# First weight halves made behind the first attention, the first routing divided over four blocks, and a wider schedule of the third normalisation

**Trace summary.** One profiled execution on the slowest core, in us unless ns is written; L12 is line 12 of the kernel. 1 busy time (PEld: TensorE's weight loads), 2 busy tenths in 40 slices (PEclk: granted clock), 3 DMA queues, 4 the chain that ended last, 5 costly groups with the idle time before them and its releaser, 6 DMA issues.

```text
span 1645.8 us, 23602 instructions
## 1 busy us (share of the span) xinstructions
PE 1429.8 (87%) x7864; PEld 1089.2 (66%) x7864; DVE 1066.8 (65%) x2403; ACT 850.2 (52%) x1583; POOL 374.4 (23%) x310
## 2 busy tenths in 40 slices
PE   6799968999987799877889999899899796699975
PEld 5677856888876698765335556565556684588942
DVE  4688866765676577622665766565655556699966
ACT  1466643222212555422987896786785112455575
POOL 1344343222221365411010000000000000266610
PEclk9899989999999899988999999999999899799998
DMA  8433120000000200040000000000000001000001
GB/s 251 156 78 77 31 103 1 1 1 0 0 0 1 76 1 0 9 177 0 1 1 1 1 1 1 1 1 1 1 1 0 1 1 56 0 1 1 0 1 52
DMA packets 33402, 44.60 MB, mean 27 GB/s; under 512 B 11779, under 2 KB 29317, under 8 KB 30758
## 3 DMA queue, kind: packets, MB, share of 16 engines
q1 hardware_dynamic: 33318, 43.51, 8.0%
HBM read 41.41 MB, written 2.10 MB: 26 GB/s over the span
## 4 chain that ended last, share of the span: by engine, by line
PE 42%; issue 27%; DVE 17%; ACT 8%; POOL 5%; DVEq 1%; POOLq 0%; DMA 0%; ACTq 0%; SPq 0%
PE psum L281 8%; PE psum L282 7%; PE psum L283 7%; PE psum L1869 4%; PE psum L1918 4%; POOL f_h_lo L1429 3%; PE psum L1848 3%; PE psum L693 2%; DVE a_sm L779 2%; ACT a_ring L1959 2%; DVE a_sc L823 1%; ACT a_ring L1966 1%; PE psum L711 1%; ACT a_pr L1030 1%; PE psum L1858 1%
## 5 line engine op out<-in xcount | busy, mean ns | idle before, releaser
L1966 ACT ACTIVATE a_ring<-a_fT,a_txt 128x512 f32<-128x512 f32 x306 | 194.2, 712 | 2.8 <-PE psum L1869 2.8
L2149 DVE TENSOR_SCALAR a_ring<-a_fT,a_txt 128x512 f32<-128x512 f32 x310 | 128.8, 482 | 86.0 <-PE psum L1869 85.5
L1959 ACT ACTIVATE a_ring<-a_ring 128x2048 f32<-128x2048 f32 (+1 forms) x80 | 146.8, 1855 | 32.9 <-DVE a_ring L2149 32.6
L1869 PE MATMUL psum<-a_ring,a_wide 128*32 128x512 f32 x1232 | 153.5, 602 | 8.5 <-ACT a_ring L1959 6.5
L1053 POOL TENSOR_TENSOR a_pr<-a_pr,a_rs 128x1232 f32<-128x1232 f32 x48 | 108.0, 2250 | 201.7 <-DVE a_rs L783 201.7
L2015 POOL TENSOR_TENSOR rstd<-ve,mhalf 128x4 f32<-128x4 f32 x12 | 13.0, 1085 | 553.7 <-DVE ve L2104 553.7
L281 PE MATMUL psum<-a_A,a_lnT 128*128 (+2 forms) x288 | 115.9, 402 | 20.8 <-DVE a_lnT_lo L834 20.1
L1918 PE MATMUL psum<-f_wd,m_h 128*128 128x256 f32 x512 | 121.1, 379 | 0.3 <-DVE x L2229 0.2
L936 ACT ACTIVATE a_pT<-psum 128x512 fp32r<-128x512 f32 (+1 forms) x144 | 65.4, 487 | 95.1 <-PE psum L693 94.6
L281 PE MATMUL psum<-a_VO,a_pT 128*128 (+1 forms) x320 | 95.1, 297 | 14.6 <-DVE a_pT_lo L768 12.9
L1918 PEld LDWEIGHTS psum<-f_wd,m_h 128*128 128x128 f32 x512 | 96.8, 189 | 16.4 <-issue 0.6
(11 more groups left out here) (327 smaller groups left out, 3736.8 us busy)
## 6 DMA issues: line engine op xcount, KB each, us to landing
a_fs<-in_fside SPq DMA_DIRECT2D x8, 1232.0 KB, 7.1
a_mk<-in_mask SPq DMA_DIRECT2D x4, 616.0 KB, 9.1
a_wk<-in_a_Wk SPq DMA_DIRECT2D x2, 1024.0 KB, 4.9
a_wv<-in_a_Wv SPq DMA_DIRECT2D x2, 1024.0 KB, 7.3
a_wqT<-in_a_WqT SPq DMA_DIRECT2D x2, 1024.0 KB, 9.3
a_wo<-in_a_Wo SPq DMA_DIRECT2D x2, 1024.0 KB, 11.2
x<-in_x SPq DMA_DIRECT2D x2, 1024.0 KB, 13.7
f_wg<-in_f_wg SPq DMA_DIRECT2D x1, 2048.0 KB, 8.5
```

The source lines that it names most:

```text
L1869: ins = eng.matmul(bank(RHO)[32 * q:32 * q + 32], wide[:, e, 31 - r:63 - r], ring[i % RING][:, q, :], start=k == 0, stop=r == last and e = ...
L1959: eng.activation(to[:, 0:len(ts), :], to[:, 0:len(ts), :], ACT.Tanh).then_inc(tanh_done, 1)
L1966: ins = eng.activation(to[:, q, :], fT[c % 2][:, e, :], ACT.Tanh, bias=txt[:, e, col:col + 1])
L2149: ins = eng.tensor_scalar(ring[i % RING][:, q, :], fT[c % 2][:, e, :], txt[:, e, col:col + 1], None, ALU.add)
```

**Starting point.**

| | us |
|---|---|
| median of 3 runs | 1650.44 (1647.56 to 1653.11) |
| profiled execution | 1647.74 |
| span of the profile | 1645.8 |
| TensorE busy | 1429.8 (87%) |
| VectorE busy | 1066.8 (65%) |
| ScalarE busy | 850.2 (52%) |
| GpSimd busy | 374.4 (23%) |

**Task.**

```python
x = x + _L0_xattn_ref(_layernorm(x), ctx_1024, ctx_1024, fside, mask, ...)
x = x + _L0_ffn_ref(_layernorm(x), ...)      # the first feed-forward
...
def _L0_ffn_ref(x, router_w, correction_bias, gate_w, up_w, down_w, shared_gate_w, shared_up_w, shared_down_w):
    ...
    shared_out = jax.nn.silu(sg) * su @ shared_down_w.T
    topk_idx, w, _scores = _route(xf, router_w, correction_bias)   # sigmoid, top 2 of 4 groups, top 4, weights divided by their sum
    combine = jnp.zeros((S, E)).at[jnp.arange(S)[:, None], topk_idx].add(w)
    h = jax.nn.silu(g) * u
    routed = jnp.einsum('esh,ehc->sc', h * combine.T[:, :, None], down_w)
    return shared_out + routed
...
x = x + _L2_xattn_ref(_layernorm(x), ...)    # tanh(text + feature) . w over 77 texts, softmax, gates
x = x + _L2_ffn_ref(_layernorm(x), ...)      # behind the third normalisation of the middle stage
```

**Change tried.** The upper and lower halves of the first two weight groups are made by ScalarE in the bodies `t` = 18 and 20 of the first attention, and by GpSimd in its bodies 20 and 21, both ahead of the barrier; the upper halves take the place of the attention's folded weights `A` and `A_lo`. The first chunk's routing starts behind its first block and runs 8 steps behind each of the blocks 0 to 3. In the middle stage the third normalisation begins 0.4 earlier in the list, its steps stand 1.1 apart and not 0.5, `up3` begins 1.6 later, and the last two `down3` of a chunk stand earlier behind their products.

```diff
--- before.py
+++ after.py
@@ -314,6 +314,7 @@
         "out_ready",
         "x_added",
         )}
+        first_halves = {}
         attention_tiles = {"tiles": 0, "means": 0, "sc_steps": 0, "split": 0, "shifted": 0}
 
         def attention(L):
@@ -1032,6 +1033,11 @@
                     take_scores(2)
                     for g in range(3):
                         exps(g)
+                    if L.fside and isinstance(t, int) and t in (NT + 2, NT + 4):
+                        eng.wait_ge(weights_loaded, loads_until["f0_"])
+                        eng.wait_ge(s["sc_ready"], 3 * (T0 + NT))
+                        for j in range(first_halves["pieces"]):
+                            first_halves["upper"](eng, (t - NT - 2) // 2, j)
                 pipeline(eng, NT, LEAD, 2, body)
             parts["scalar"].append(act_main)
 
@@ -1071,6 +1077,9 @@
                         if has_before(T, 2):
                             eng.wait_ge(s["sc_steps"], SC0 + NSC * (T - 1))
                         eng.tensor_scalar(mf[i][:].rearrange("p (h k) -> p h k", k=S2), of_tile(mk, T, 0, H, CT), -L.mask_value, 1.0, ALU.mult, ALU.mult).then_inc(s["mask_made"], 1)
+                    if L.fside and isinstance(t, int) and t in (NT + 4, NT + 5):
+                        for j in range(first_halves["pieces"]):
+                            first_halves["lower"](eng, t - NT - 4, j)
                 pipeline(eng, NT, NT if L.fside else LEAD, 2, body)
             parts["gpsimd"].append(pool_main)
             attention_tiles["tiles"] += NT
@@ -1185,11 +1194,12 @@
             wu = W(n + "wu", [P, KT, nf * P]) if gated else None
             wd = W(n + "wd", [P, nf, D])
             R = Region(start, region_end(n))
-            lnT = R(n + "lnT", [P, KT, NC * CN], F32R)
-            lnT_lo = R(n + "lnT_lo", [P, KT, NC * CN], F32R)
             wg_hi = R(n + "wg_hi", [P, KT, nf * P], F32R)
             wu_hi = R(n + "wu_hi", [P, KT, nf * P], F32R) if gated else None
             wd_hi = R(n + "wd_hi", [P, nf, D], F32R)
+            assert R.at <= start + 2 * KT * B * HK * 4
+            lnT = R(n + "lnT", [P, KT, NC * CN], F32R)
+            lnT_lo = R(n + "lnT_lo", [P, KT, NC * CN], F32R)
 
             W_lo = Region(*weights_at[n])
             wg_lo = W_lo(n + "wg_lo", [P, KT, nf * P], F32R)
@@ -1304,12 +1314,9 @@
 
             def act_weights(eng, c):
 
-                if c == 2:
-                    for j in range(PIECES):
-                        upper_part(eng, 1, j)
                 if experts and c == 3:
                     eng.activation(sel_r[:], sel[:], ACT.Copy).then_inc(sel_done, 1)
-            parts["scalar"].append(lambda eng: [upper_part(eng, 0, j) for j in range(PIECES)])
+            first_halves["upper"], first_halves["lower"], first_halves["pieces"] = upper_part, lower_part, PIECES
 
             def dve_weights(eng):
                 if experts:
@@ -1322,11 +1329,6 @@
                 more.first()
             normalise(n, lnx, lnT, lnT_lo, (logits, turn_logits, take_logits, take_turned) if experts else None, dve_weights, act_weights)
 
-            def pool_weights(eng):
-                for k in range(IN_LN):
-                    for j in range(PIECES):
-                        lower_part(eng, k, j)
-            parts["gpsimd"].append(pool_weights)
             if experts:
                 more.then(tl_done, cw_done)
 
@@ -1574,12 +1576,16 @@
 
             def after(self, eng, c, m):
 
-                if m == -1:
-                    if isinstance(c, int) and c == 0:
+                if isinstance(c, int) and c == 0:
+                    if m == -1:
                         eng.wait_ge(self.tl_done, 1)
-                        for _ in self.route(eng, 0):
-                            pass
+                        self.next = self.route(eng, 0)
+                    if 0 <= m < 4:
+                        for _ in range(8):
+                            next(self.next, None)
+                    if m == 3:
                         eng.wait_ge(self.tl_done, NC)
+                if m == (3 if isinstance(c, int) and c == 0 else -1):
                     self.next = self.route(eng, c + 1)
                 if m > 4:
                     for _ in range(5):
@@ -1715,7 +1721,7 @@
             F1_STEP = (1, 1, 3.6, 1.2)
 
             def F3(c):
-                return 40 * (c + 1) + 8
+                return 40 * (c + 1) + 9.6
             for c in range(NC):
                 put_normalise(1, c, F1(c) - (6, 6, 3, 3)[c], 0.5)
                 for m in range(NG1):
@@ -1745,15 +1751,15 @@
                 put(A + 2.9, "dots", c)
                 put(A + 3.9, "gate", c)
                 put(A + 4.2, "apply", c)
-                put_normalise(3, c, A + 5.4, 0.5)
-                put(A + 7.4, "logits", c)
-                put(A + 7.6, "tanh_logits", c)
+                put_normalise(3, c, A + 5.0, 1.1)
+                put(A + 9.2, "logits", c)
+                put(A + 9.4, "tanh_logits", c)
                 for m in range(NG3):
                     at = F3(c) + 2.5 * m
                     put(at, "up3", c, m)
                     put(at + 1.0, "act3", c, m)
                     put(at + 1.3, "mul3", c, m)
-                    put(at + 5.1, "down3", c, m)
+                    put(at + {NG3 - 2: 3.2, NG3 - 1: 1.6}.get(m, 5.1), "down3", c, m)
                     if m % 2:
                         put(at + 6.2, "add3", c, m // 2)
                 put(F3(c) + 0.5, "turn_logits", c)
```

**Outcome.** The kernel now needs 0.68% more time.

| | before | after |
|---|---|---|
| median, us | 1651.34 (6 runs, 1647.56 to 1653.11) | 1663.41 (6 runs, 1657.1 to 1664.51) |
| ratio to before | 1 | 1.0068, 95% interval 1.005 to 1.0087 |
| span of the profile, us | 1645.8 | 1661.6 |
| TensorE busy, us | 1429.8 | 1436.0 |
| VectorE busy, us | 1066.8 | 1066.7 |

The kernel became slower by 0.68%, about 11 us. VectorE did the same work. What grew is waiting, and TensorE's busy time by 6.2 us, at a mean granted clock of 0.942 where it had been 0.951 (as a share of the full 2.4 GHz).

A forecast was written before the change was run, and what follows sets the result against it. It took a chain through a barrier to bound the work around the first feed-forward, and TensorE the middle stage. 1650.4 + 8 (first feed-forward) - 6 (third normalisation) gave about 1652 us, range 1642 to 1662.

The forecast's parts named there:

- a cost of about 8 us in the first feed-forward: First feed-forward: barrier 12.4 us later, less 8 us back in the normalisation, plus 4 us for the routing; about 8 slower.
- the divided routing: First chunk's routing over blocks 0 to 3: starts later and meets GpSimd's subtractions; 0 to 8 us lost, 4 likely.
- the gain of the third normalisation: Middle stage: turns spread over more tanh steps cut TensorE's waits of 17.2 and 10.7 us; 6 us off.
- The barrier: End of first attention: six GpSimd subtractions delay it from 229.4 to 241.9, 12.4 us; normalisation gives 8 us back.

**Why the prediction was wrong.**

It gave 1652 us, 1642 to 1662, a cost of about 8 us in the first feed-forward and a gain of 6 in the middle stage, and held a time within 0.3% of before for likeliest. The kernel took 1663.41 us, 0.68% slower. The main cause is the divided routing, which alone costs 0.53%. Two terms of the sum were off: the divided routing by 4.7 us (4 taken, 8.7 measured alone, a slow restart of TensorE in it) and the gain of the third normalisation by 4.2 (6 taken, 1.8 measured alone).

**The barrier: right.** It was said that GpSimd's six subtractions would hold the barrier 12.4 us and that the normalisation, freed of them, would give 8 back. (The sum is off in its last digit: 227.4 and 14.3 give 241.7 and not 241.9.) The barrier came 11.6 us later, 7.7 came back. With the weight halves moved and nothing else changed, the first up-product came 3.9 us later in the trace and the kernel was 0.24% (0.14 to 0.34) slower.

The Trainium skill says in "SBUF — State Buffer", section "Who interferes with whom", that a VectorE instruction with two SBUF inputs, or a tensor_scalar in a two-port mode, and a GpSimd instruction that reads SBUF shut each other out for a whole instruction. The trace agrees: four tensor_scalar operations of the normalisation went from 7.72 to 1.37 us once GpSimd was done.

**The divided routing: the step that failed.** The first chunk's 29 routing steps were spread behind blocks 0 to 3, and the prediction took "0 to 8 us lost, 4 likely", from about 17.4 us of VectorE work that begin later. It is the main cause of the measured outcome: with the routing divided and nothing else changed the kernel took 1660.44 us against 1650.59, ratio 1.0053 (1.0036 to 1.007). From the first up-product to the turn of the routing weights it took 27.5 us, and 27.9 with the whole change, where 20.0 had been, so the loss up to the turn alone was at the end of the range and not in its middle. Two things make it. VectorE had begun the routing 3.7 us ahead of the first up-product, while TensorE still worked on the logits; now it began 4.4 us behind it and had idled 6.7 us. And the steps came to stand beside GpSimd: five of them took 7.2 us more than alone, so the work put at 17.4 us took 23.3 (267.83 to 291.13). Their weights were told apart on the whole change: with GpSimd's subtractions for the third weight group moved from beside the routing to beside blocks 4 to 6, the turn came after 23.3 us; with 16 of the 29 steps put back in the idle time, after 22.8; with both, after 18.6. The two losses are nearly additive, 4.6 and 5.1 of together 9.3 us. In whole time neither remedy was worth as much: the three kernels took 1660.42, 1657.42 and 1656.61 us (ratios to before 1.0062, 1.005 and 1.0043, where the whole change had 1.0068). With the subtractions moved they came late for block 8, which lost 3.3 us there, 1.7 of it TensorE's wait.

**The clock: put at nothing.** The prediction priced the late turn but not what a TensorE that stands 13.9 us does next: its granted clock was 0.52 in the 6.2 us behind the wait, and block 4 reached VectorE 6.2 us after the turn and not 3.4, 2.8 us more. The length of the wait hardly mattered: behind waits of 4.7 and 9.3 us the same way took 2.0 and 1.7 us more than before. The kernel before had a slow stretch of its own, at 0.57 from 267 to 271 us behind a wait of 4.3 us for the first product, which lies within its 20.0 us to the turn. With the steps put back and the subtractions moved, the wait was 0.59 us and the turn ran at the full rate (0.60 us and not 1.01). The Trainium skill, "TensorE: Matmul & The Clock Gate", section "What's actually happening", has an idle array run at 1.2 GHz until it has been busy for a while; the trace agrees, with 0.52 behind the wait and 1.00 in the next 6.5 us.

**The third normalisation: right way, too large.** "I take 6 us off"; with only the list of the middle stage changed the kernel took 1648.61 us against 1650.59, 2.0 us less, ratio 0.9989 (0.998 to 0.9999). In the stage itself the mechanism held: 5.1 us with this part alone, 7.0 with the whole change. With this part alone TensorE's wait for normalised tiles fell from 17.2 to 8.4 us, and a new one of 6.9 us for VectorE's adds appeared. But some 2.8 us were lost again in the drain of the fourth and last attention (38.4 or 38.5 us, not 35.5 to 35.7), at a granted clock of 0.83 to 0.84 and not 0.94, in all five profiles with this part and in none of the three without. That the clock goes with the longer drain is shown; what in the new order lowers it is open.

By themselves the halves, the routing and the list give +4.0, +8.7 and -1.8 us by their ratios, 10.9 together, and the whole change 11.2. So they add up within the noise.

**What to carry to other kernels.**

A chain of short VectorE steps is cheapest where VectorE and GpSimd are both idle, even if it delays the first product: look for what the next engine in line waits for at the end of it (here the turn ahead of block 4), not at its start. Before work is moved ahead of a barrier, ask which engine arrives there last and add the whole moved work from the moment its input exists. And where a change makes TensorE wait, price the slow restart too: here it came to 1.7 to 2.8 us behind waits of 4.7 to 13.9 us, and came even behind a wait of 1.7 us.

**What the runs showed of the hardware.**

- A VectorE step of 0.2 us on 128x64 elements took 2.4 us: it waited for the GpSimd instruction that was running, a subtraction of 2.40 us. The holding goes both ways: a subtraction of 128x1024 on GpSimd took 3.31 us and not 2.40 when a VectorE step was already under way.
- The VectorE operations with one input in PSUM (the two products of a block) were not held (0.69 us at 275.81 in the kernel before, beside a GpSimd piece from 275.64 to 276.94), and a 128x1024 reduction took 1.21 us with a GpSimd piece starting in it.
- A wait of TensorE of 1.7 us was followed by 3.5 us at a granted clock of 0.52 (301.9 to 305.4 us, in the kernel with the steps put back and the subtractions moved); in the 6.2 us ahead of the wait it had been 1.00.
- The work ahead of the change, some 230 us long and the same in all kernels, ended up to 2.5 us apart in the eight profiles; and with another order in the middle stage, which ends at about 1325 us, the granted clock was another (0.84 and not 0.94) over some 24 us from about 1560 us on.
